# A scan, a router and eight experts on one core: a shorter prologue, an expert unit half a round earlier, and one unit fewer

## The chip, the core and the metric

The kernel runs on one core of a Trainium2 chip. The core has TensorE (matmuls and weight loads), VectorE, ScalarE, GpSimd and SyncE (which issues DMAs); in the rows they are PE and PEld, DVE, ACT, POOL and SP. Each engine works through its own queue in order and waits for others at semaphores. The metric is device time in microseconds. Three runs of the kernel before took 574.71 to 576.10 us, median 576.03.

## The reference, cut to what matters

```python
# x: [32, 256, 128]
def ssm(x):                                   # along the 256 positions
    Bx = einsum('bsi,ni->bsn', x, B_w)
    state = tanh(exp(-min(A, 10)) * state + Bx[:, t])      # t = 0 .. 255, one after the other
    return h @ Wo.T + bo
def moe(x):                                   # 8 experts, 2 for each of 8192 tokens
    logits = x @ gate_w.T; top_v, top_i = top_k(logits, 2); probs = softmax(top_v)
    for each expert e: acc += w_e * ((silu(x @ wg[e].T) * (x @ wu[e].T)) @ wd[e].T)   # inner size 512
x = x + layernorm(ssm(layernorm(x)))
out = x + layernorm(moe(layernorm(x)))
```

All of it is float32. Matrices of the experts are multiplied as a high and a low part (each float32 in a rounded form), three products in place of one.

## The kernel before, in words

**Tokens.** A tile is 128 tokens: 32 sequences at 4 positions. Four tiles are a group, so there are 64 tiles and 16 groups, and a group is 16 steps of the recurrence.

**The prologue.** Constants are made, small weights prepared, and the first four groups (`AHEAD`, L306) get their first normalisation (`ln1`): statistics on VectorE, a reciprocal root on GpSimd (a power of -0.5), three tiles applied by ScalarE and one by VectorE (L881, L1087), a transpose on TensorE and a copy back by ScalarE (L875). VectorE also centres the output bias `bo` and splits it into a high and a low part (L1105 to L1116).

**The rounds.** There are 22 rounds (`in_round(c, u)`), written out for each engine. Round c steps the recurrence through group c (c below 16): VectorE makes `drive` (L1226), ScalarE its tanh (L932), 16 times. Everything else is put between these steps at fixed places. A round has four quarters of four steps. In them the kernel treats: one late group of the first normalisation per quarter, until the groups have run out; the output projection of group c-1 (L789 adds the bias by two matmuls with one row each, high and low part; L793 multiplies); the second normalisation and the router of groups c-2 to c-5; the scatter of group c-5, eight indirect DMAs by GpSimd (L554) that put the rows of each token, first and second choice, at the place of their expert in `x_sorted`. The rows of the second choice are a copy of those of the first, made by VectorE (L1365). Rounds 2 to 7 also load, transpose and centre the experts' weights.

**Units.** A unit is 256 rows of one expert in `x_sorted`; there are `MT` = 72, and the work of a unit is the same whatever it holds. `turn_of(c, q)` says which unit a quarter of a round works on: two units in each round, a unit in two halves, the first one in round `R0` = 9. For each half m of a unit ScalarE copies the weights' high part (`part_high`, L925), VectorE takes the low part as the difference (`part_low`, L1149), TensorE multiplies gate and up (L664 to L666), ScalarE applies silu (L904), VectorE multiplies (L1125), and TensorE multiplies down one unit later (L692). Ahead of that the rows are loaded by SyncE (L453), transposed (L653) and split (L910, L1132). High and low parts have three buffers each (`WB`), and the high part of half m + 1 is copied in the quarter of half m.

**Tables.** Which expert and which rows a unit has comes from the counts of the router, in five tables. Table 0, for units 0 to 3, needs the first three groups; it is worked out in rounds 7 and 8 (`table_starts`, `table_holds`, `table_rows`, `table_made`).

**After the rounds.** Units 26 to 71 run alone (`alone`, and the loops from `FIRST_ALONE` on). In the same stretch GpSimd gathers the results of each token, group after group (L584, eight indirect DMAs), and adds the two choices (L592); two groups at a time get their squares from ScalarE (`SQUARES_AT`, L1044), their root from GpSimd (`POWERS`, L599), their last normalisation and sum from VectorE (`FINISH_AT`, L1505), and go out (`OUT_AT`). Groups 14 and 15 are finished behind the last unit, with `spread_one` and `finish_one`. A gather waits for the stores of the units that hold its tokens.

The order is written out by hand; no planner moves anything.

Of the kernel before, what the change touches and what calls it, by code (L numbers as in the profile page):

```python
# [25 lines left out]
ALU = mybir.AluOpType  # L26
# [33 lines left out]
def build(nc, x, A, B_w, Wo, bo, gate_w, w_gate, w_up, w_down, out):  # L60
# [13 lines left out]
    XB, YB, WB, PACK = 6, 2, 3, 4  # L74
# [5 lines left out]
    R0, UPR = 9, 2  # L80
# [4 lines left out]
    for f in range(NF - 1):  # L85
        assert FIRST[f + 1] <= 4 * COUNTED[f] - 7 and FIRST[f + 1] % PACK == 0
        assert UPR * (COUNTED[f + 1] + 6 - R0) <= FIRST[f + 1]
# [25 lines left out]
    assert all(m >= n + XB for m, n in zip(OUT_AT, FINISH_AT))  # L113

# [5 lines left out]
    with ctx:  # L120
# [15 lines left out]
        w_hi, w_lo = sb("w_hi", [P, WB, 512], F32R), sb("w_lo", [P, WB, 512], F32R)  # L136
# [19 lines left out]
        bo_sum = sb("bo_sum", [1, 1])  # L156
        bo_row = sb("bo_row", [1, D])
        bo_parts = sb("bo_parts", [1, 2, D], F32R)
        ones_r = sb("ones_r", [1, P], F32R)
# [132 lines left out]
        def unit_exists(n):  # L292

            return not isinstance(n, int) or 0 <= n < MT
# [11 lines left out]
        AHEAD = GPC  # L306
# [34 lines left out]
        def turn_of(c, q):  # L341

            return UPR * (c - R0) + q // 2 if c >= R0 else None
# [8 lines left out]
        TURNS = MT + 2  # L352
        FIRST_ALONE = UPR * (NG + LAST - R0)
# [14 lines left out]
        def _(sp):  # L368
            for c in range(NCH):
# [5 lines left out]
                if c == 0:  # L375
# [3 lines left out]
                    sp.dma_start(bo_row[:], bo.rearrange("(a d) -> a d", a=1)).then_inc(small_in, 16)  # L379
# [93 lines left out]
            for n in range(MT):  # L473
# [11 lines left out]
            for n in range(MT, MT + XB):  # L485
                store_rows(n - XB)
                if n in OUT_AT:
                    store_out(OUT_AT.index(n))
# [6 lines left out]
        def _(pool):  # L495
# [116 lines left out]
            powers(NG - 1)  # L612
# [7 lines left out]
        def _(pe):  # L620
# [21 lines left out]
            pe.wait_ge(bo_ok, 6)  # L642
# [16 lines left out]
            def glu(m, bank, which, done):  # L659
                for k in range(IC // 2):  # L660
                    acc = ps[:, bank, k * UR:(k + 1) * UR]
                    cols = slice((2 * k + which) * P, (2 * k + which + 1) * P)
                    hi, lo = w_hi[:, m % WB, cols], w_lo[:, m % WB, cols]
# [34 lines left out]
            def unit_starts(n):  # L698
# [6 lines left out]
                if n < MT and n % PACK == 0:  # L705
# [73 lines left out]
            def in_round(c, u):  # L779
                def late_transposes(j):  # L780
                    m, _ = stage(c, 4 * j)
                    if late(m - 2):
                        ln1(AHEAD + m - 2, m % 2)
                turn(turn_of(c, 0), 0)
                if valid(c - 1):
# [27 lines left out]
                if valid(c - 4):  # L813
# [3 lines left out]
                    if c >= R0:  # L817
# [15 lines left out]
                if table_at(c - 1) is not None and table_at(c - 1) < NF - 1:  # L833
                    table_rows(table_at(c - 1))
# [32 lines left out]
            for n in range(FIRST_ALONE, MT + 1):  # L867
# [4 lines left out]
        def _(act):  # L872
# [41 lines left out]
            def part_high(m):  # L914

                n = m // 2
                if unit_exists(n):
# [6 lines left out]
                    wait_for(act, u_mm, m - WB + 1)  # L924
                    act.copy(w_hi[:, m % WB, :], part_of(m, listed[n])).then_inc(part_hi, 1)  # L925

            def in_round(c, u):
                def step(s):
# [13 lines left out]
                    if n is not None:  # L942
                        half = s // 4 % 2
                        if n == 0 and half == 0 and part == 0:
                            xe_high(0)
                            part_high(0)
                        if part == 0:
                            part_high(2 * n + half + 1)
# [43 lines left out]

                def chances():
# [16 lines left out]
                step(4)  # L1010
                step(5)
                step(6)
# [33 lines left out]
            for n in range(FIRST_ALONE, MT):  # L1046
                xe_high(n + 1)
                part_high(2 * n + 1)
                silu(2 * n)
                part_high(2 * n + 2)  # L1050
# [5 lines left out]
            for g in range(2 * len(SQUARES_AT), NG):  # L1056
                squares(g)
# [3 lines left out]
        def _(dve):  # L1061
# [49 lines left out]
            dve.tensor_copy(ones_r[:], ones_f[0:1, :]).then_inc(bo_ok, 1)  # L1111
            dve.tensor_copy(bo_parts[:, 0, :], bo_row[:]).then_inc(bo_ok, 1)
# [472 lines left out]
```

## Time and profile before

| what | before |
|---|---|
| median of 3 runs | 576.03 us |
| profiled execution | 575.24 us, span 572.9 us |
| TensorE busy (matmuls) | 488.6 us (85%) |
| VectorE busy | 447.3 us (78%) |
| ScalarE busy | 340.9 us (60%) |
| GpSimd busy | 336.4 us (59%) |
| chain of waits, by engine | TensorE 54%, VectorE 21%, ScalarE 9%, issue 7%, GpSimd 2% |
| TensorE's granted clock, mean | 0.933 |

Busy shares are means over stages that have different limits, so the stretches of the section below are more telling than this table. Matmuls are pipelined and their ends modelled: a TensorE that is busy for a whole stretch is not thereby at its peak. In the chain of waits each piece is followed back to what released it.

### The profile page before, as it was taken

The numbers are of one execution on the slowest core, as the hardware profiler recorded it, in microseconds if no ns is written. First come the engines' busy times: TensorE is split into PE (matmuls) and PEld (weight loads), VectorE is DVE, ScalarE is ACT, GpSimd is POOL, SyncE is SP. The second block draws the span as 40 slices with busy tenths as digits, with TensorE's granted clock in tenths as the row PEclk, the third lists the DMA queues.
The fourth block names the chain that finished last, engine by engine and source line by source line (L and its number), as shares of the span: only waits on it lengthen the run. The fifth ranks groups of instructions, "written<-read, shape, count | busy, mean of one in ns | idle before, by whom it ended". The sixth has DMA issues, their size and how long they took to land.

```text
span 572.9 us, 14314 instructions
## 1 busy us (share of the span) xinstructions
PE 488.6 (85%) x3795; PEld 452.1 (79%) x3795; DVE 447.3 (78%) x1728; ACT 340.9 (60%) x1043; POOL 336.4 (59%) x342
## 2 busy tenths in 40 slices
PE   1478686749989899889999989999999999899992
PEld 1256464538878798779999989999999999899991
DVE  4688567767889789888988887777777787988885
ACT  2699877656667666666654344555455666555541
POOL 4233227773555655467767105777887747757762
PEclk9868789767989999899999999999999999999996
DMA  9605447556736554276778733333333323244334
GB/s 197 142 1 172 161 130 222 188 202 241 248 127 221 208 200 160 101 256 237 272 259 286 221 104 94 106 105 93 103 99 102 100 62 103 82 143 139 116 102 133
DMA packets 65600, 89.32 MB, mean 156 GB/s; under 512 B 8937, under 2 KB 39922, under 8 KB 65522
## 3 DMA queue, kind: packets, MB, share of 16 engines
q1 hardware_dynamic: 57330, 71.55, 39.3%
q0 software_dynamic: 8192, 16.86, 10.0%
q8 instruction: 33, 0.54, 0.4%
q14 instruction: 45, 0.37, 0.2%
HBM read 28.52 MB, written 59.85 MB: 154 GB/s over the span
## 4 chain that ended last, share of the span: by engine, by line
PE 54%; DVE 21%; ACT 9%; issue 7%; POOL 2%; DVEq 1%; DMA 1%; ACTq 1%; POOLq 0%; SPq 0%
PE ps L692 16%; PE ps L664 10%; PE ps L665 9%; PE ps L666 9%; DVE w_lo L1149 4%; DVE drive L1226 3%; DVE hidT L1125 2%; PE ps L653 2%; ACT w_hi L925 2%; PE ps L793 2%; ACT act_m L904 2%; ACT hid L932 2%; DVE st L1314 1%; POOL x_sorted L554 1%; PE ps L790 1%
## 5 line engine op out<-in xcount | busy, mean ns | idle before, releaser
L664 PE MATMUL ps<-xeT_hi,w_hi 128*128 128x256 f32 x576 | 180.1, 313 | 24.4 <-ACT act_m L904 11.8
L665 PE MATMUL ps<-xeT_lo,w_hi 128*128 128x256 f32 x576 | 165.0, 286 | 0.0
L666 PE MATMUL ps<-xeT_hi,w_lo 128*128 128x256 f32 x576 | 164.9, 286 | 0.0
L554 POOL DMA_INDIRECT x_sorted<-xr,pos x128 | 129.3, 1010 | 56.8 <-issue 34.0
L692 PE MATMUL ps<-Wd,hidT 128*128 x1152 | 153.4, 277 | 0.2
L692 PEld LDWEIGHTS ps<-Wd,hidT 128*128 128x128 f32 x1152 | 141.7, 193 | 1.2 <-issue 0.7
L664 PEld LDWEIGHTS ps<-xeT_hi,w_hi 128*128 128x128 f32 x576 | 111.5, 194 | 29.2 <-issue 20.8
L904 ACT ACTIVATE act_m<-ps 128x512 f32<-128x512 f32 x144 | 85.6, 595 | 77.2 <-PE ps L666 77.2
L1125 DVE TENSOR_TENSOR hidT<-act_m,ps 128x512 f32<-128x512 f32 x144 | 98.5, 684 | 39.1 <-ACT act_m L904 31.1
L1149 DVE TENSOR_TENSOR w_lo<-W,w_hi 128x512 fp32r<-128x512 f32 x144 | 107.5, 746 | 24.3 <-ACT w_hi L925 21.3
L665 PEld LDWEIGHTS ps<-xeT_lo,w_hi 128*128 128x128 f32 x576 | 111.7, 194 | 0.0
L666 PEld LDWEIGHTS ps<-xeT_hi,w_lo 128*128 128x128 f32 x576 | 111.2, 193 | 0.0
L584 POOL DMA_INDIRECT H<-y_sorted,pos x64 | 64.2, 1003 | 52.3 <-issue 47.1
L932 ACT ACTIVATE hid<-drive 128x32 f32<-128x32 f32 x256 | 58.6, 229 | 57.4 <-DVE drive L1226 55.4
L925 ACT CAST w_hi<-W 128x512 fp32r x144 | 89.0, 618 | 5.2 <-PE ps L666 3.0
L1226 DVE SCALAR_TENSOR_TENSOR drive<-hid,decay 128x32 f32<-128x32 f32 x255 | 63.4, 249 | 22.1 <-ACT hid L932 19.8
L910 ACT CAST xeT_hi<-ps 128x256 fp32r<-128x256 f32 x72 | 26.5, 369 | 55.2 <-PE ps L653 54.8
L566 POOL TENSOR_TENSOR rs<-ve,half 128x8 f32<-128x8 f32 (+1 forms) x17 | 28.4, 1673 | 47.2 <-DVE ve L1326 34.7
L535 POOL TENSOR_TENSOR rs<-ve,half 128x4 f32<-128x4 f32 x16 | 16.1, 1008 | 34.9 <-DVE ve L1080 34.9
L584 POOL DMA_INDIRECT hid<-y_sorted,pos x32 | 30.5, 953 | 9.8 <-issue 9.8
L584 POOL DMA_INDIRECT tmp<-y_sorted,pos x32 | 30.5, 952 | 9.8 <-issue 9.8
L1132 DVE TENSOR_TENSOR xeT_lo<-ps,xeT_hi 128x256 fp32r<-128x256 f32 x72 | 30.2, 419 | 7.3 <-ACT xeT_hi L910 7.1
(163 smaller groups left out, 704.6 us busy)
## 6 DMA issues: line engine op xcount, KB each, us to landing
y_sorted<-zero SPq DMA_DIRECT2D x64, 512.0 KB, 4.5
stage_in<-x_sorted SPq DMA_DIRECT2D x72, 129.0 KB, 2.4
y_sorted<-y_out SPq DMA_DIRECT2D x72, 128.0 KB
X<-in_L_attn_x_dram SPq DMA_DIRECT2D x16, 256.0 KB, 7.3
out_dram<-H SPq DMA_DIRECT2D x32, 128.0 KB
stage_in<-in_L_ffn_wg_dram SPq DMA_DIRECT2D x8, 256.0 KB, 4.5
stage_in<-in_L_ffn_wu_dram SPq DMA_DIRECT2D x8, 256.0 KB, 3.3
stage_in<-in_L_ffn_wd_dram SPq DMA_DIRECT2D x8, 256.0 KB, 3.1
```

The lines of the kernel that those rows point to most:

```text
L554: pool.indirect_dma_start(out=x_sorted, out_offset=bass.IndirectOffsetOnAxis(ap=pos[:, w, GT * g + k:GT * g + k + 1], axis=0), in_=xr[:, g ...
L584: pool.indirect_dma_start(out=to, out_offset=None, in_=y_sorted, in_offset=bass.IndirectOffsetOnAxis(ap=pos[:, w, GT * g + k:GT * g + k + ...
L664: pe.matmul(acc, hi, xeT_hi[:, m // 2 % 2, :], start=True, stop=False)
L665: pe.matmul(acc, hi, xeT_lo[:, m // 2 % 2, :], start=False, stop=False)
L666: last = pe.matmul(acc, lo, xeT_hi[:, m // 2 % 2, :], start=False, stop=True)
L692: last = pe.matmul(ps[:, y_bank(n), a * D:(a + 1) * D], hidT[:, at[0], at[1]:at[1] + P], Wd[:, bass.ds((listed[n] * IC + i) * D, D)], star ...
L904: act.activation(act_m[:, m % 2, :], ps[:, gate_bank(m), :], ACT.Silu).then_inc(silu_ok, 1)
L925: act.copy(w_hi[:, m % WB, :], part_of(m, listed[n])).then_inc(part_hi, 1)
L932: act.activation(hid[:, u, at_step(s):at_step(s) + NB], drive[:, s % 2, :], ACT.Tanh).then_inc(h_ok, 1)
L1125: dve.tensor_tensor(hidT[:, m % 4, :], act_m[:, m % 2, :], ps[:, up_bank(m), :], ALU.mult).then_inc(hid_ok, 1)
L1149: dve.tensor_tensor(w_lo[:, m % WB, :], part_of(m, listed[n]), w_hi[:, m % WB, :].bitcast(F32), ALU.subtract).then_inc(part_lo, 1)
L1226: dve.scalar_tensor_tensor(out=dst, in0=before, scalar=decay[:, 0:1], in1=hid[:, u, at_step(s):at_step(s) + NB], op0=ALU.mult, op1=ALU.add ...
```

## The change

- `AHEAD` goes from 4 to 2: two groups are normalised in front of the scan; the other fourteen follow in rounds 0 to 3, one per quarter, as before.
- `R0` goes from 9 to 8, and the units are shifted by half a round (`AHEAD_OF`): unit 0 takes the second half of round 8, and each later unit stands half a round earlier. Table 0 is worked out within round 7. The units left behind the rounds begin with 27.
- The last unit, 71, goes (`MU = MT - 1`): 16384 rows in eight experts fill at most 71 units of 256. One store of zeros takes the place of its store.
- The high parts have four buffers and are copied one quarter earlier, the low parts where they were.
- The copy of the second choice goes from VectorE, behind step 9, to ScalarE, behind step 5.
- The bias lies in two rows, the high part in one and the low part in the other, and one matmul with two rows adds it. To make it VectorE has two more instructions in the prologue.
- Squares, finishing and output of the groups are placed up to two units earlier; groups 12 and 13 are squared from unit 65 in place of 67 and finished in units 69 and 70 in place of behind the last unit; group 14's variances stand in front of the last output copy.

```diff
-    R0, UPR = 9, 2
+    R0, UPR = 8, 2
+    AHEAD_OF = UPR * R0 + 1
-    SQUARES_AT = (50, 52, 54, 56, 58, 62, 67)
-    FINISH_AT = (58, 60, 62, 64, 66, 69)
+    SQUARES_AT = (50, 52, 54, 56, 58, 62, 65)
+    FINISH_AT = (57, 59, 61, 63, 65, 67, 69)
-    OUT_AT = (64, 66, 68, 70, 74, 77)
+    OUT_AT = (63, 65, 67, 69, 71, 73, 76)
-    POWERS = {9: (0, 1), 10: (2, 3), 11: (4,), 13: (5,), NG - 1: (6,)}
+    POWERS = {9: (0, 1), 10: (2, 3), 11: (4,), 13: (5,), 14: (6,)}
-        AHEAD = GPC
+        AHEAD = 2
         def turn_of(c, q):
-            return UPR * (c - R0) + q // 2 if c >= R0 else None
+            n = UPR * c + q // 2 - AHEAD_OF
+            return n if n >= 0 else None
# TensorE, in_round
+                if table_at(c - 1) == 0:
+                    table_rows(0)
-                    for h in range(2):
-                        pe.matmul(tiles4(ps, 3 - u), ones_r[:], bo_parts[:, h:h + 1, :].broadcast_to([1, GT, D]),
-                                  start=h == 0, stop=False)
+                    pe.matmul(tiles4(ps, 3 - u), ones_r[:], bo_parts[:].broadcast_to([2, GT, D]), start=True, stop=False)
# ScalarE
-                    wait_for(act, u_mm, m - WB + 1)
-                    act.copy(w_hi[:, m % WB, :], part_of(m, listed[n])).then_inc(part_hi, 1)
+                    wait_for(act, u_mm, m - WH + 1)
+                    wait_for(act, part_lo, m - WH + 1)
+                    act.copy(w_hi[:, m % WH, :], part_of(m, listed[n])).then_inc(part_hi, 1)
                         if part == 0:
-                            part_high(2 * n + half + 1)
+                            part_high(2 * n + half + 2)
+                def second_rows():
+                    if valid(c - 4):
+                        g = c - 4
+                        act.wait_ge(l2_x, GT * (g + 1))
+                        act.copy(xr[:, g % 3, 1, :, 0:D], xr[:, g % 3, 0, :, 0:D]).then_inc(rows_ok, 1)
                 step(4)
+                if c == R0:
+                    part_high(0)
+                    part_high(1)
                 step(5)
+                second_rows()
# VectorE, in_round
+                if c == R0:
+                    part_low(0)
-                second_rows()
                 step(12)
                 add_x(2)
+                if table_at(c) == 0:
+                    table_holds(0, STEPS_OF[0])
                 step(15)
+                if table_at(c) == 0:
+                    table_made(0)
# VectorE, behind the rounds
+                if n == MU:
+                    dve.wait_ge(mixed, NG - 1)
+                    spread_one(NG - 2)
-            dve.wait_ge(mixed, NG - 1)
-            spread_one(NG - 2)
-            finish(len(FINISH_AT))
```

On VectorE, in the prologue, this is what followed the first group's root before (`st`, `mv` and `ve` are a group's statistics, `nmr` and `act_m` its normalisation):

```order
L1072 BN_STATS st<-X 128x6 x4
L1077 BN_AGGR mv<-st 128x2 x4
L1080 TENSOR_SCALAR ve<-mv 128x4
L1067 SCALAR_TENSOR_TENSOR nmr<-mv,rs 128x4
L1087 TENSOR_SCALAR act_m<-X,rs,nmr 128x128
L1072 BN_STATS st<-X 128x6 x4
L1077 BN_AGGR mv<-st 128x2 x4
```

And at the same place of the changed kernel:

```order
L1090 BN_STATS st<-X 128x6 x4
L1095 BN_AGGR mv<-st 128x2 x4
L1098 TENSOR_SCALAR ve<-mv 128x4
L1085 SCALAR_TENSOR_TENSOR nmr<-mv,rs 128x4
L1105 TENSOR_SCALAR act_m<-X,rs,nmr 128x128
L1118 TENSOR_SCALAR a_col<-a_col 128x1
L1120 COPY BwT<-ps 128x128
```

The statistics of the third group are gone from here; the small weights follow at once.

On ScalarE, in the second quarter of a round that works on units, before (`hid<-drive` is the tanh of a step, `w_hi` the high part, `act_m<-ps` silu, `xnT` the router's transposed input):

```order
L932 ACTIVATE hid<-drive 128x32 x2
L925 ISA
L925 COPY w_hi<-W 128x512
L932 ACTIVATE hid<-drive 128x32 x2
L904 ACTIVATE act_m<-ps 128x512
L932 ACTIVATE hid<-drive 128x32
L991 COPY xnT<-ps 128x512
```

And in the changed kernel:

```order
L939 ACTIVATE hid<-drive 128x32 x2
L932 ISA
L932 COPY w_hi<-W 128x512
L939 ACTIVATE hid<-drive 128x32
L1004 COPY xr<-xr 128x4x128
L939 ACTIVATE hid<-drive 128x32
L910 ACTIVATE act_m<-ps 128x512
L939 ACTIVATE hid<-drive 128x32
L997 COPY xnT<-ps 128x512
```

The second choice's copy (`xr<-xr`) now stands between two steps of the recurrence. The high part stands where it stood, but it is that of the next half but one.

On VectorE, at the end, before (`y_out` is a unit's output copy, `fst` to `fv` a group's variances, the last row the add of the last group's two choices):

```order
L1156 TENSOR_TENSOR y_out<-ps,stage_in 128x256 x2
L1533 BN_STATS fst<-H 128x6
L1535 BN_AGGR fmv<-fst 128x2
L1537 TENSOR_SCALAR fv<-fmv 128x1
L1539 TENSOR_SCALAR fv<-sq 128x3
L1505 SCALAR_TENSOR_TENSOR H<-H,fr,X 128x128 x8
L1554 TENSOR_TENSOR H<-H,tmp 128x512
```

And in the changed kernel:

```order
L1178 TENSOR_TENSOR y_out<-ps,stage_in 128x256
L1528 BN_STATS fst<-H 128x6
L1530 BN_AGGR fmv<-fst 128x2
L1532 TENSOR_SCALAR fv<-fmv 128x1
L1534 TENSOR_SCALAR fv<-sq 128x3
L1178 TENSOR_TENSOR y_out<-ps,stage_in 128x256
L1573 TENSOR_TENSOR H<-H,tmp 128x512
```

The eight instructions that finish groups 12 and 13 are no longer between group 14's variances and the last add.

## Rows read from the trace of the kernel before

**Rows 1.** Busy time by stretch: rounds 2, 3, 8, 9, 10 to 15, units alone.

```profile
core 0: us, PE busy (x) PEld busy (x) DVE busy (x) ACT busy (x) POOL busy (x), PEclk, DMA share, GB/s
42.90:56.00 13.10, 10.52 (x56) 8.51 (x54) 10.97 (x68) 12.45 (x45) 5.13 (x6) 0.79 0.52 165
56.00:67.00 11.00, 5.83 (x39) 4.41 (x38) 6.73 (x34) 9.89 (x38) 1.76 (x2) 0.93 0.50 158
113.00:125.40 12.40, 7.52 (x40) 5.45 (x38) 9.94 (x67) 7.19 (x31) 9.74 (x11) 0.65 0.40 136
125.40:147.40 22.00, 17.82 (x115) 16.06 (x116) 15.95 (x76) 13.78 (x45) 11.12 (x11) 0.73 0.79 281
147.40:251.40 104.00, 91.02 (x704) 82.72 (x703) 88.05 (x423) 67.01 (x244) 59.42 (x55) 0.95 0.51 177
340.70:553.20 212.50, 207.24 (x1767) 205.49 (x1767) 166.86 (x339) 118.04 (x294) 150.93 (x145) 1.00 0.35 100
```

**Rows 2.** Chain of waits, GpSimd in rounds 7 and 8: start, us, what.

```profile
105.21 1.68 POOL rs L566
...
116.98 1.68 POOL rs L566
```

**Rows 3.** List of waits, rounds 10 to 15: us in total, times, longest.

```profile
PE ps L664 <- ACT act_m L904: 10.8, 10, 2.6
DVE w_lo L1149 <- ACT w_hi L925: 10.3, 14, 1.6
```

**Rows 4.** Chain of waits, units alone.

```profile
438.16 0.89 PE ps L692 x8
...
443.03 0.89 PE ps L692 x8
```

**Rows 5.** Timeline at the end: start, us, engine, line, what, [idle before <-releaser].

```profile
545.23 1.27 POOL L592 TENSOR_TENSOR H<-H,tmp 128x512 f32<-128x512 f32 x1 [1.70 <-DMA tmp<-y_sorted,pos]
...
548.74 0.96 POOL L584 DMA_INDIRECT H<-y_sorted,pos  x1 [2.23 <-DMA y_sorted<-y_out]
...
557.80 0.94 POOL L584 DMA_INDIRECT tmp<-y_sorted,pos  x1 [0.30 <-issue]
...
564.75 0.69 DVE L1554 TENSOR_TENSOR H<-H,tmp 128x512 f32<-128x512 f32 x1
```

**Rows 6.** Timeline of the prologue, VectorE.

```profile
10.82 0.34 DVE L1087 TENSOR_SCALAR act_m<-X,rs,nmr 128x128 f32<-128x128 f32 x1
...
14.63 0.34 DVE L1087 TENSOR_SCALAR act_m<-X,rs,nmr 128x128 f32<-128x128 f32 x1
...
16.59 0.28 DVE L1114 TENSOR_TENSOR bo_parts<-bo_row,bo_parts 1x128 fp32r<-1x128 f32 x1
...
21.83 0.18 DVE L1221 COPY drive<-hid 128x32 f32<-128x32 f32 x1 [4.51 <-ACT hid L897]
```

**Rows 7.** Chain of waits, rounds 1 to 5, the bias matmuls.

```profile
31.20 1.22 PE ps L790 x2
...
78.60 0.72 PE ps L790 x2
```

**Rows 8.** Timeline of rounds 8 and 9.

```profile
120.19 0.46 DVE L1365 COPY xr<-xr 128x512 f32<-128x512 f32 x1
120.19 0.96 POOL L554 DMA_INDIRECT x_sorted<-xr,pos  x1 [0.30 <-issue]
120.45 0.38 SPq L453 DMA_DIRECT2D stage_in<-x_sorted  x1
...
122.99 0.66 PE L653 MATMUL ps<-ident,stage_in 128*128 128x128 f32 x2 [0.48 <-issue]
...
128.62 0.55 PE L664 MATMUL ps<-xeT_hi,w_hi 128*128 128x256 f32 x1 [4.97 <-DVE w_lo L1149]
```

**Rows 9.** Timeline at unit 65.

```profile
523.99 0.60 ACT L904 ACTIVATE act_m<-ps 128x512 f32<-128x512 f32 x1
...
527.37 1.30 POOL L592 TENSOR_TENSOR H<-H,hid 128x512 f32<-128x512 f32 x1
```

More of the change, by code:

```diff
@@ L73, in build @@
     MT = 2 * NTOK // UR + E
-    XB, YB, WB, PACK = 6, 2, 3, 4
+    MU = MT - 1
+    XB, YB, WH, WL, PACK = 6, 2, 4, 3, 4
     SPARE = E * CAP
@@ L155, in build @@
         a_col = sb("a_col", [P, 1])
[L156 to L159, printed above, removed]
+        bo_sum = sb("bo_sum", [2, 1])
+        bo_row, bo_low = sb("bo_row", [2, D]), sb("bo_low", [2, D])
+        bo_high, bo_parts = sb("bo_high", [2, D], F32R), sb("bo_parts", [2, 1, D], F32R)
+        ones_r = sb("ones_r", [2, P], F32R)
         BwT, WoT = sb("BwT", [P, P]), sb("WoT", [P, P])
@@ L292, in unit_exists @@
         def unit_exists(n):
-            return not isinstance(n, int) or 0 <= n < MT
+            return not isinstance(n, int) or 0 <= n < MU
         def in_rounds(eng, body):
@@ L350, in table_at @@
             return None
[L352 to L353 removed]
+        TURNS = MU + 2
+        FIRST_ALONE = UPR * (NG + LAST) - AHEAD_OF
         def gate_bank(m):
@@ L472, in _ @@
             sp.wait_ge(w_t, NW)
-            for n in range(MT):
+            for n in range(MU):
                 if n >= XB:
@@ L484, in _ @@
                     store_out(OUT_AT.index(n))
-            for n in range(MT, MT + XB):
+            for n in range(MU, MU + XB):
                 store_rows(n - XB)
+                if n == MU + XB - 1:
+                    sp.dma_start(y_sorted[ROWS - UR:ROWS, :].rearrange("(p a) d -> p (a d)", a=2), zero[:, 0:2 * D]
+                                 ).then_inc(y_st[MU % YB], 16)
                 if n in OUT_AT:
@@ L704, in unit_starts @@
                     t_x(0)
-                if n < MT and n % PACK == 0:
+                if n < MU and n % PACK == 0:
                     for j, e in enumerate(experts_of(pe, n // PACK)):
@@ L832, in in_round @@
                               start=True, stop=True).then_inc(cn_mm, 1)
-                if table_at(c - 1) is not None and table_at(c - 1) < NF - 1:
+                if table_at(c - 1) is not None and 0 < table_at(c - 1) < NF - 1:
                     table_rows(table_at(c - 1))
@@ L866, in _ @@
             pe.wait_ge(x1_ok, GT * NG)
-            for n in range(FIRST_ALONE, MT + 1):
+            for n in range(FIRST_ALONE, MU + 1):
                 alone(n)
@@ L1044, in squares @@
                     act.activation(xnT[:, at:at + P], H[:, j, :], ACT.Square, accum_out=sq[:, j:j + 1]).then_inc(f_sq, 1)
-            for n in range(FIRST_ALONE, MT):
+            for n in range(FIRST_ALONE, TURNS):
                 xe_high(n + 1)
-                part_high(2 * n + 1)
+                part_high(2 * n + 2)
                 silu(2 * n)
-                part_high(2 * n + 2)
+                part_high(2 * n + 3)
                 silu(2 * n + 1)
@@ L1054, in _ @@
                         squares(2 * SQUARES_AT.index(n - i) + i)
-            for g in range(2 * len(SQUARES_AT), NG):
-                squares(g)
+                if n == MU - 1:
+                    squares(NG - 2)
+            squares(NG - 1)
         @block.vector
@@ L1403, in in_round @@
                 one_hot()
-                if table_at(c - 1) is not None and table_at(c - 1) < NF - 1:
+                if table_at(c - 1) is not None and 0 < table_at(c - 1) < NF - 1:
                     table_holds(table_at(c - 1), STEPS_OF[table_at(c - 1)])
@@ L1424, in in_round @@
                 step(8)
-                if table_at(c - 1) is not None and table_at(c - 1) < NF - 1:
+                if table_at(c - 1) is not None and 0 < table_at(c - 1) < NF - 1:
                     table_made(table_at(c - 1))
@@ L1506, in finish, with spread_one, finish_one @@
                                                  in1=X[:, j, :], op0=ALU.mult, op1=ALU.add).then_inc(f_ok, 1)
+            def spread_one(g):
+                dve.bn_stats(fst[:, g, :], H[:, GT * g, :]).then_inc(f_st, 1)
+                dve.wait_ge(f_st, g + 1)
+                dve.bn_aggr(fmv[:, g, :], fst[:, g, :]).then_inc(f_mv, 1)
+                dve.wait_ge(f_mv, g + 1)
+                dve.tensor_scalar(fv[:, GT * g:GT * g + 1], fmv[:, g, 1:2], EPS, None, ALU.add).then_inc(f_ve, 1)
+                dve.wait_ge(f_sq, (GT - 1) * (g + 1))
+                dve.tensor_scalar(fv[:, GT * g + 1:GT * (g + 1)], sq[:, GT * g + 1:GT * (g + 1)], 1.0 / D, EPS,
+                                  ALU.mult, ALU.add).then_inc(f_ve, 1)
+            def finish_one(g):
+                dve.wait_ge(f_rs, NG // 2 + g - NG + 2)
+                for j in range(GT * g, GT * (g + 1)):
+                    dve.scalar_tensor_tensor(out=H[:, j, :], in0=H[:, j, :], scalar=fr[:, j:j + 1], in1=X[:, j, :],
+                                             op0=ALU.mult, op1=ALU.add).then_inc(f_ok, 1)
             for n in range(FIRST_ALONE, TURNS):
```

51 lines of the change are left out of this document (17 added, 34 removed).

## The prediction

> **What bounds the kernel now.** I cut the span at the beginning of rounds (every sixteenth tanh) and asked for the busy time of each engine in each stretch [rows 1]. The reader is to see four stages with four limits. Rounds 0 to 3 are ScalarE's: in round 2, which carries the early normalisation and the weights, it is busy 12.45 of 13.10 us. From round 5 to the middle of round 8 GpSimd sets the pace. The chain of waits runs through its reciprocal roots and its scatters, and two successive roots stand 116.98 - 105.21 = 11.77 us apart [rows 2], which is a round. Rounds 10 to 15 hold two expert units each and take 104.00 / 6 = 17.33 us. There no engine is full (VectorE 88.05, TensorE 91.02, ScalarE 67.01 of 104.00), because the recurrence makes them wait for each other in turn. The list of waits names the largest one of VectorE: the low weight part waits for ScalarE's high part, 10.3 us in 14 places, while TensorE's gate waits 10.8 us for silu [rows 3]. The stage after the scan is TensorE's. The chain there is matmul after matmul, one unit every 443.03 - 438.16 = 4.87 us [rows 4]; with all disturbances the stage takes 212.50 us for 42 units, 5.06 each [rows 1]. The end hangs on the last group's gather, issued from 548.74 to 558.74, and on VectorE, which comes to add its rows at 564.75 only [rows 5].
>
> The sums are made against the profiled execution, 575.24 us (span 572.9, the rest around it); the median of the three runs, 576.03, is 0.8 above it.
>
> **The prologue.** Groups 2 and 3 leave it. VectorE's last normalisation of group 0 starts at 10.82 and that of group 2 at 14.63, so two groups are 3.81 us. The output bias gets two more small instructions in the same queue, ahead of the last normalisation, each like the 0.28 of its neighbour. The scan, which started at 21.83, starts 3.81 - 0.5 = 3.3 us earlier [rows 6]; bounds -3.8 to -2.7.
>
> **The same two groups inside the scan.** They now occupy half of round 3. ScalarE is busy 9.89 of 11.00 us there, and 12.45 of 13.10 in round 2, with a full load of normalisation [rows 1]. Six more normalising instructions and a copy bring round 3 near round 2. The cost lies between 0 (if the weights' DMA sets round 3 anyway) and 2.1; I take +1.7, nearer to the full round.
>
> **One bias matmul in place of two.** The pair is on the chain in four of the early rounds, with 1.22 us the first time and 0.72 the last [rows 7]. Half a pair is 0.36 to 0.61, so 1.4 to 2.4 in all; I take -1.6, since round 2 is ScalarE's anyway. Later rounds have it beside VectorE's work, at nothing.
>
> **Unit 0 in round 8.** Rounds 8 and 9 took 12.40 + 22.00 = 34.40 us [rows 1]. Against 17.33, round 9 contains 4.67 us of start: TensorE's first gate waits 4.97 us [rows 8]. A unit adds (17.33 - 12.40) / 2 = 2.5 us to half a round. After the change round 8 is 12.40 + 2.5 + a start, and round 9 is a usual one. The start is not smaller: table 0 is ready a round earlier, but the rows of unit 0 need the scatter of the third group, and this ends right before the root at 116.98 [rows 2]. The load is then issued at 117 to 120 instead of 120.45, and its transposes come 2.5 us after it (122.99 now, [rows 8]), while the second half of round 8 wants them from its first step. ScalarE's queue stands at that copy, with eight tanh steps behind it. I put the start at 5.3: 20.2 + 17.3 = 37.5, so +3.1; bounds +1.5 (a start as in round 9, with the two first weight copies hidden in front of it) and +8 (four to five us more).
>
> **High parts two quarters ahead, second copy by ScalarE.** In rounds 9 to 15 (seven, round 9 now a usual one) VectorE loses the wait for the high part, 10.3 / 6 = 1.72 us a round [rows 3], and the second-choice copy, 0.46 [rows 8]: at most 2.2 a round. The other bound is 0, for what VectorE gains may be lost again at its next wait (tanh, silu). TensorE is busy 91.02 / 6 = 15.2 us a round, so a round can hardly fall below that. I take 1.25 a round, a little over half: 7 x 1.25 = -8.8, bounds 0 and -15. ScalarE has 37 of 104 us free for its new copy (0.60 is what its silu takes on as many elements, [rows 9]); it stands behind step 5 in the queue, where a tanh is late if the copy is not through. Without that cover it would cost 7 x 0.6 = 4. The added wait of the high part on an older low part is met two quarters before; behind it stand a tanh and silu.
>
> In front of this lies the scatter-bound stretch, and there a rule was to be weighed. The copy that leaves VectorE started at 120.19 together with a scatter of GpSimd that took 0.96 us, like those without a copy beside them [rows 8]; so I count nothing for rounds 5 to 8. The Trainium skill, page "SBUF — State Buffer", section "Who interferes with whom", says that such a copy of VectorE holds a port pair that GpSimd needs for writing the descriptors of its DMAs, and that the loser blocks for the whole instruction. By it every scatter-bound round would be shorter by up to one copy, 0.46 us, some 1.4 us in three rounds; by the row, nothing.
>
> **Units behind the scan.** One unit moves from there into round 8: -4.9 at the undisturbed pace. The prefetch takes little off the disturbances of 0.19 us a unit (8 us in all, bound -3): they lie where GpSimd's adds run beside VectorE's low parts; -0.6. Against it, ScalarE now squares groups 12 and 13 from unit 65. Its second silu of that unit starts at 523.99, but the add of group 12 runs from 527.37 to 528.67 [rows 9]: ScalarE stands for 4.1 us, with the next unit's input copy, weight copy and silu behind it. TensorE has most of a unit (4.87) of matmuls ready to cover it. Bounds 0 and +4.1, I take +1.0. Together +0.4.
>
> **The removed unit and the end.** Unit 71 is empty, and without it TensorE ends 4.87 us earlier. The finish of groups 12 and 13 moves into units 69 and 70, that of group 14's variances in front of the last output copy, so VectorE is free when the last gather lands: 558.74 + 1.70 (what the add at 545.23 waited for its gather, [rows 5]) = 560.4 in place of 564.75. The gain is 4.3, not 4.87, for the gather is late next. The moved root ahead of this gather takes 1.68 [rows 2] of the 2.23 that GpSimd waited for the stored unit [rows 5]. Bounds -4.9 and -2.
>
> **Sum.** -3.3 + 1.7 - 1.6 + 3.1 - 8.8 - 4.9 + 0.4 - 4.3 = -17.7, so 557.5 against 575.24; the median being 0.8 higher, I say 558.
>
> **Rivals.**
> *The rounds keep their length.* VectorE finds the next wait where the one for the high part was, and the new copy on ScalarE delays tanh. For it: TensorE's 10.8 us of waiting for silu, as large as the wait that goes [rows 3]. Against: ScalarE is free for a third of the time [rows 1]. The term of -8.8 becomes -1: 566.
> *The rounds fall to TensorE's limit.* -15 in place of -8.8: 552. For it: VectorE, without the copy, would be at 14.2 us a round. Against: two engines both near their limits seldom reach them.
> *The start in round 8 costs its upper bound,* since scatter, load and transposes stand in a row in front of eight tanh steps: +8 in place of +3.1: 563.
> *Slower: TensorE loses its clock behind the scan.* It was granted 1.00 there, the upper level of 2.4 GHz, and 0.73 on average in round 9, after an idle stretch of 4.97 us [rows 1, 8]. If the stop at unit 65 (or an earlier one of ScalarE) idles it long enough for the lower level, each unit run at 1.2 GHz costs 4.87 us more. From the fourth such unit on (18 / 4.87 = 3.7) the kernel is slower than before; with five it is 582. Against: the waits of this stage leave the clock at 1.00 now.
>
> **How the numbers follow.** Forecast 0.48, rounds that keep their length 0.20, rounds at the limit 0.18, dear start 0.10, clock 0.04. The first four are all faster by more than 0.3% (1.7 us, about what a measurement of this kernel can tell from no change); the clock case lies mostly above. Faster 0.95, same 0.01, slower 0.04. The range goes from 549 (rounds at the limit, and a prologue and end at their better bounds) to 567 (rounds unchanged, with a little more).
>
> **What would show it.** The first step of the recurrence near 18.5 us instead of 21.83; round 3 near 12.7; roots 11.8 us apart in rounds 6 and 7 as before; round 8 near 20 and round 9 near 17; the wait of the low part for the high part gone from the list and rounds 10 to 15 near 16.1; 44 units behind the scan at 4.87 to 5.06; the last add right after the gather lands, with the end 8 us behind it. I am wrong if rounds 10 to 15 stay above 17, if ScalarE's copy shows as the releaser of VectorE's steps, or if the granted clock behind the scan falls under 1.00.

## The result: 567.16 us in place of 575.37, less than half of the forecast gain

The changed kernel takes 567.16 us (median of 4 runs, 565.65 to 572.28), the kernel before 575.37 in the same comparison. The ratio is 0.9884, 95% interval 0.9844 to 0.9924: 8.2 us between the medians, 4 to 9 by the interval, where 18 were forecast; the range (549 to 567) is missed by 0.2. Run again later, it stands at 568.73 us and a ratio of 0.9871 (0.9819 to 0.9924). The profiled execution, from which the rows below come, is the fastest of the four: 565.65 us with a span of 563.9, against 575.24 and 572.9 before; TensorE's mean granted clock is 0.948.

First the busy time by stretch, as in [rows 1]: rounds 2, 3, 7, 8, 9, 10 to 15, then units 26 and 27, and units 28 to 69. The profile of the changed kernel:

```profile
core 0: us, PE busy (x) PEld busy (x) DVE busy (x) ACT busy (x) POOL busy (x), PEclk, DMA share, GB/s
39.70:52.50 12.80, 8.78 (x56) 7.09 (x54) 11.04 (x68) 12.44 (x45) 5.23 (x6) 0.90 0.52 169
52.50:65.30 12.80, 9.40 (x49) 7.30 (x48) 9.28 (x56) 12.46 (x45) 3.73 (x4) 0.79 0.41 122
98.00:112.30 14.30, 10.16 (x54) 8.04 (x54) 9.58 (x67) 9.36 (x37) 11.33 (x12) 0.65 0.63 191
112.30:130.90 18.60, 12.86 (x71) 10.47 (x71) 12.09 (x65) 12.28 (x41) 10.75 (x11) 0.72 0.76 270
130.90:146.50 15.60, 14.63 (x124) 13.30 (x123) 14.51 (x74) 12.15 (x42) 7.60 (x7) 1.00 0.41 141
146.50:244.20 97.70, 88.77 (x698) 80.61 (x697) 86.11 (x417) 70.28 (x250) 58.44 (x54) 0.97 0.56 192
311.40:329.90 18.50, 13.33 (x110) 12.61 (x111) 11.18 (x41) 5.14 (x11) 0.00 (x0) 0.91 0.59 194
329.90:545.80 215.90, 208.15 (x1766) 205.51 (x1766) 171.19 (x359) 117.30 (x293) 153.46 (x144) 1.00 0.37 104
```

And of the kernel before, round 7 and the same units 26 and 27, and 28 to 69:

```profile
101.00:113.00 12.00, 8.60 (x48) 6.64 (x47) 8.92 (x59) 8.64 (x36) 9.64 (x10) 0.77 0.64 202
325.50:338.10 12.60, 10.56 (x85) 9.76 (x85) 11.17 (x39) 5.29 (x11) 0.00 (x0) 1.00 0.56 181
338.10:550.80 212.70, 207.44 (x1769) 205.65 (x1768) 166.58 (x340) 118.03 (x294) 149.14 (x143) 1.00 0.35 100
```

The reader is to compare lengths. Rounds 10 to 15 are 6.3 us shorter. Units 26 and 27 take 18.50 us in place of 12.60, and TensorE, busy 10.56 of 12.60 before, is busy 13.33 of 18.50 at a granted clock of 0.91. A stretch of units is counted from the first silu of its first unit to that of the unit behind it. Laid along the span, forecast and measurement part most at one place:

| stretch of the program | forecast, us | measured, us |
|---|---|---|
| start of the scan | -3.3 | -2.8 |
| rounds 0 to 6 | +0.1 | -0.2 |
| rounds 7 to 9 (3.1 for the start, less 1.25 gained in round 9) | +1.8 | +2.1 |
| rounds 10 to 15 | -7.5 | -6.3 |
| from there to the start of unit 26, one unit fewer | -4.9 | -6.9 |
| **up to the start of unit 26** | **-13.8** | **-14.1** |
| units 26 and 27 | 0 | **+5.9** |
| units 28 to 69 | +0.4 | +3.2 |
| from the start of unit 70 to the end | -4.3 | -4.0 |
| **span** | **-17.7** | **-9.0** |

Up to unit 26 the sum is right within 0.3 us, though its rows are not: the rounds gain 1.2 us less than forecast, and the stretch behind them 2.0 more. That these cancel is luck. Then 5.9 us go in two units.

**What stops there.** SyncE's queue, in order. The columns are start, us, engine and line, what, count. First before, then the changed kernel, each at turn 28 of SyncE's loop over units: the load of a unit, the first two of the tail clears (zeros behind each expert's last row), two stores of zeros of 1 MB, and the store of unit 23.

```profile
314.83 0.37 SPq L453 DMA_DIRECT2D stage_in<-x_sorted  x1
319.17 1.45 SPq L434 DMA_DIRECT2D x_sorted<-zero  x2
320.66 0.43 SPq L398 DMA_DIRECT2D y_sorted<-zero  x1
321.14 1.33 SPq L402 DMA_DIRECT2D y_sorted<-zero  x1
323.83 0.36 SPq L461 DMA_DIRECT2D y_sorted<-y_out  x1
```

```profile
302.70 0.37 SPq L457 DMA_DIRECT2D stage_in<-x_sorted  x1
312.65 1.90 SPq L438 DMA_DIRECT2D x_sorted<-zero  x2
314.59 0.44 SPq L402 DMA_DIRECT2D y_sorted<-zero  x1
315.06 0.66 SPq L406 DMA_DIRECT2D y_sorted<-zero  x1
317.09 0.36 SPq L465 DMA_DIRECT2D y_sorted<-y_out  x1
```

The first tail clear must wait until the last scatter is done, since it writes into the same table. Before, 4.3 us lay between the load and this clear (314.83 to 319.17). Now SyncE comes to it half a round earlier, and the last scatter does not keep pace: 10.0 us (302.70 to 312.65). All that time the store of unit 23 stands behind it. The list of SyncE's waits names the wait (us in total, times, longest), first before, then in the changed kernel:

```profile
SPq L432 <- DMA x_sorted<-xr,pos: 2.8, 1, 2.8
```

```profile
SPq L436 <- DMA x_sorted<-xr,pos: 8.4, 1, 8.4
```

And this is who waits for that store, from the timeline of the changed kernel:

```profile
322.98 0.42 DVE L1178 TENSOR_TENSOR y_out<-ps,stage_in 128x256 f32<-128x256 f32 x1 [6.30 <-DMA y_sorted<-y_out]
323.54 0.33 SPq L465 DMA_DIRECT2D y_sorted<-y_out  x1
...
323.76 1.85 PE L698 MATMUL ps<-Wd,hidT 128*128 x8 [4.78 <-DVE y_out L1178]
```

VectorE's output copy two units on needs the buffer that the store empties. It waits 6.30 us, and TensorE's down matmul, which needs that copy's place, 4.78. The store was issued at 317.09 and let VectorE go at 322.98, 5.9 us later, with the two stores of 1 MB right ahead of it in the queue.

### The profile page after: what moved, and what is told of

Its sections match the earlier page's. It is cut to its first block and busy times, and to the rows that moved or that the text cites. A ratio compares the mean times of both kernels' runs of the same rounds, so it can differ in the third digit from the quotient of the medians.

```text
span 563.9 us, 14292 instructions
## 1 busy us (share of the span) xinstructions
PE 479.5 (85%) x3737; PEld 443.7 (79%) x3737; DVE 438.9 (78%) x1708; ACT 345.5 (61%) x1054; POOL 337.8 (60%) x342
## 5 line engine op out<-in xcount | busy, mean ns | idle before, releaser
L670 PE MATMUL ps<-xeT_hi,w_hi 128*128 128x256 f32 x568 | 176.4, 311 | 17.8 <-ACT act_m L910 7.8
L671 PE MATMUL ps<-xeT_lo,w_hi 128*128 128x256 f32 x568 | 161.6, 285 | 0.0
L672 PE MATMUL ps<-xeT_hi,w_lo 128*128 128x256 f32 x568 | 161.6, 284 | 0.0
L1147 DVE TENSOR_TENSOR hidT<-act_m,ps 128x512 f32<-128x512 f32 x142 | 97.4, 686 | 41.6 <-ACT act_m L910 36.5
L670 PEld LDWEIGHTS ps<-xeT_hi,w_hi 128*128 128x128 f32 x568 | 109.0, 192 | 22.7 <-issue 16.4
L671 PEld LDWEIGHTS ps<-xeT_lo,w_hi 128*128 128x128 f32 x568 | 109.2, 192 | 0.0
L672 PEld LDWEIGHTS ps<-xeT_hi,w_lo 128*128 128x128 f32 x568 | 108.7, 191 | 0.0
L932 ACT CAST w_hi<-W 128x512 fp32r x142 | 87.7, 618 | 9.9 <-issue 4.9
L939 ACT ACTIVATE hid<-drive 128x32 f32<-128x32 f32 x256 | 58.7, 229 | 40.5 <-DVE drive L1248 38.2
L1178 DVE TENSOR_TENSOR y_out<-ps,stage_in 128x256 f32<-128x256 f32 x71 | 29.8, 419 | 12.2 <-DMA y_sorted<-y_out 8.6
L591 POOL DMA_INDIRECT tmp<-y_sorted,pos x32 | 33.0, 1030 | 9.8 <-issue 9.8
```

What stands on the lines that cost most here:

```text
L591: pool.indirect_dma_start(out=to, out_offset=None, in_=y_sorted, in_offset=bass.IndirectOffsetOnAxis(ap=pos[:, w, GT * g + k:GT * g + k + ...
L670: pe.matmul(acc, hi, xeT_hi[:, m // 2 % 2, :], start=True, stop=False)
L671: pe.matmul(acc, hi, xeT_lo[:, m // 2 % 2, :], start=False, stop=False)
L672: last = pe.matmul(acc, lo, xeT_hi[:, m // 2 % 2, :], start=False, stop=True)
L932: act.copy(w_hi[:, m % WH, :], part_of(m, listed[n])).then_inc(part_hi, 1)
L939: act.activation(hid[:, u, at_step(s):at_step(s) + NB], drive[:, s % 2, :], ACT.Tanh).then_inc(h_ok, 1)
```

## The experiments

Two theories stood against each other after the result. A: the wait in SyncE's queue makes the stop. B: the stores of zeros in front of the held store make it, by their traffic. Beside this, parts of the change were undone or moved one by one; the single bias matmul, the unit that went and the order of the end were not.

**Tail clears later.** They begin one turn later, three to a turn, so that the store of unit 23 is ahead of them. (The loop that reads `TAILS` is not shown.)

```diff
-    TAILS_AT = 28
+    TAILS = {29: (0, 1, 2), 30: (3, 4, 5), 31: (6, 7)}
```

> The eight stores of zeros behind the experts' last rows move in SyncE's queue from its turns 28 to 31 to turns 29 to 31 (three, three, two). Theory A: what ate the gain is that SyncE waits there for the last scatter (from 302.7 to 312.7 us) with the store of unit 23 behind it, so that the output copy of unit 25 waits 6.3 us and TensorE's down matmul 4.8 us behind it. Then units 26 and 27 take 5 to 6.5 us each in place of 8.2 and 10.4, that wait goes, and the profiled time is 565.65 - 6 = about 560. Rival B: the store is late because two stores of 1 MB of zeros stand in front of it in the DMA queue (issued at 317.1, landed at 323); these stay where they are, the landing stays near 6 us, and at most 2 us are gained: 563.5 or more.

Measured: 563.45 us, ratio 0.9798 (0.9725 to 0.9872). Units 26 and 27 take 13.58 us in place of 18.52, and VectorE's wait for the store is gone. That is A's sign; the time itself lies 0.05 us under the bound set for B.

**Big zero stores early.** The two of 1 MB go to turns 22 and 24; the tail clears stay at 28.

```diff
+                if n < (len(clears) - NW // 3) // 2:
+                    clear(NW // 3 + 2 * n)
+                    clear(NW // 3 + 2 * n + 1)
+                if n in (22, 24):
+                    clear(len(clears) + (n - 22) // 2)
```

> Only the two 1 MB stores of zeros move, from SyncE's turn 28 to turns 22 and 24; the wait for the last scatter stays in front of the store of unit 23. Theory A: the store can still not be issued before about 315, so the output copy waits 3 us or more and at most 2 us are gained: 563.5 to 566. Rival B (the zeros ahead of it in the DMA queue): the store lands 2 to 2.5 us after its issue in place of 6, and 4 us are gained: 561.5.

Measured: 565.21 us, ratio 0.9823 (0.9745 to 0.9901), units 26 and 27 in 13.41 us. The time lies in the range set for A, but the stop is gone, as B has it. In SyncE's timeline the wait is still there:

```profile
306.57 0.38 SPq L457 DMA_DIRECT2D stage_in<-x_sorted  x1
316.02 1.44 SPq L438 DMA_DIRECT2D x_sorted<-zero  x2
318.23 0.33 SPq L465 DMA_DIRECT2D y_sorted<-y_out  x1
```

SyncE stands for 9.4 us here too, and nobody waits for the store of 318.23 in the end: VectorE's copy that needs its buffer starts at 320.01, 1.8 us behind the issue, without a wait. A as it was put is too narrow, and so is B: in this order the store is late by the wait, and its landing by the 2 MB in front of it; either alone is covered by VectorE's buffers.

**Both edits together.**

> Both moves together. Theory A: as the later tails alone, about 559.5 to 560. Rival B: as the early zeros alone or a little better, 561. If both causes count, this is 2 us or more below each of the two alone.

Measured: 562.74 us, ratio 0.9787 (0.9714 to 0.986); units 26 and 27 in 13.42 us. The two do not add up, as causes that only act together must not. By their times alone these three versions lie within 2.5 us of each other, and their intervals overlap that of the changed kernel. The length of units 26 and 27 is what tells: 18.0 to 20.3 us in all six profiles that keep the queue and unit 0 in round 8, and 13.4 to 13.6 in these three.

**Unit 0 in round 9 again,** with all the rest of the change. Its first weight parts are made in round 8. (Two more lines that move with it, for the low part and for a wait, are not shown.)

```diff
-    R0, UPR = 8, 2
-    AHEAD_OF = UPR * R0 + 1
+    R0, UPR = 9, 2
+    AHEAD_OF = UPR * R0
-                if c == R0:
+                if c == R0 - 1:
                     part_high(0)
                     part_high(1)
```

> Unit 0 starts in round 9 again, all else as changed (its weight parts are made in round 8). Theory A: rounds 7 to 9 take about 44.5 us in place of 48.5, one more unit stands behind the rounds (+4.9), and the stop at SyncE's wait for the last scatter (6 us) is gone, since all units are half a round later: about 560.5. Rival C: the stop has nothing to do with the half round (units 26 and 27 lose their time to the table work that VectorE does there): then the time is that of the change plus 0 to 1, 565 to 567, with 8 to 10 us for two units at the same place.

Measured: 559.27 us, ratio 0.9727 (0.9651 to 0.9804): the best of all. Rounds 7, 8, 9 and 10 to 15 in its profile:

```profile
100.00:113.10 13.10, 8.89 (x50) 6.76 (x49) 9.54 (x67) 9.15 (x36) 10.44 (x11) 0.76 0.66 189
113.10:124.80 11.70, 7.76 (x35) 5.51 (x34) 9.02 (x58) 8.57 (x35) 8.48 (x9) 0.50 0.49 162
124.80:142.70 17.90, 15.51 (x114) 14.04 (x115) 15.01 (x74) 13.27 (x44) 10.73 (x11) 0.87 0.85 306
142.70:238.00 95.30, 86.86 (x698) 79.11 (x697) 85.56 (x418) 70.22 (x250) 57.76 (x54) 0.98 0.56 196
```

Rounds 7 to 9 take 42.7 us, against 48.5 with unit 0 in round 8 and 46.4 before (42.7 to 43.9 in all four profiles with the start in round 9, 47.8 to 49.4 in the eight that have it in round 8 and the high parts two quarters ahead). So the early unit costs 5.8 us there, for the one unit that it saves behind the scan. Round 9 shows why: 17.9 us with a start in it, 2.0 more than a round of this profile (95.3 / 6 = 15.9); before, the start took 4.67. With the weight parts made a round ahead, a start in round 9 has become cheap; no run takes that edit alone, so that it is the reason is argued. In round 8 it is not: 18.60 is 11.70 plus half a round's unit, (15.9 - 11.7) / 2 = 2.1, plus 4.8. And the stop is gone as well, 12.14 us for units 26 and 27:

```profile
300.02 0.37 SPq L457 DMA_DIRECT2D stage_in<-x_sorted  x1
304.93 1.45 SPq L438 DMA_DIRECT2D x_sorted<-zero  x2
306.42 0.43 SPq L402 DMA_DIRECT2D y_sorted<-zero  x1
306.90 0.66 SPq L406 DMA_DIRECT2D y_sorted<-zero  x1
308.94 0.36 SPq L465 DMA_DIRECT2D y_sorted<-y_out  x1
```

Unit 26 begins at 311.4 us here as in the changed kernel. But the scan ends 6 us sooner (238.0 against 244.2), the last scatter with it by the time of the first tail clear (304.93 against 312.65), and SyncE's load and first tail clear are 4.9 us apart. Nothing in this queue was edited.

**The stop made again.** Unit 0 in round 9, and the tail clears two turns earlier: `TAILS_AT = 26`.

> Unit 0 starts in round 9 (as in the version at 559.3 us) and SyncE's tail clears begin two turns earlier, at 26 in place of 28. Theory (SyncE's in-order queue): the first tail clear is then issued behind the load of 289.9 us and holds the queue until the last scatter is done at about 304.9, so that the store behind it, issued at 293.4 in that version, goes out at about 306.5 and lands 2.5 to 4 later; two copies later VectorE waits for it and TensorE with it. The stop comes back in front of unit 26: units 24 to 26 together 4 to 9 us longer, 563 to 568 us. Rival (the stop hangs on something else that came with unit 0 in round 8, such as the parity of the units at the end of the scan): nothing stops, 559 us.

Measured: 572.84 us (median of ten runs), ratio 0.9938 (0.9896 to 0.9979); on this chip the version of the next experiment, without the early clears, took 560.29. Units 25 to 27 take 30.9 us in place of 18.9. The sign was right, the size not: 12 us, where 4 to 9 were expected.

```profile
290.36 0.37 SPq L457 DMA_DIRECT2D stage_in<-x_sorted  x1
305.48 1.44 SPq L438 DMA_DIRECT2D x_sorted<-zero  x2
306.95 0.98 SPq L397 DMA_DIRECT2D y_sorted<-zero  x2
309.32 0.36 SPq L465 DMA_DIRECT2D y_sorted<-y_out  x1
...
316.22 0.36 SPq L465 DMA_DIRECT2D y_sorted<-y_out  x1
```

```profile
DVE y_out L1178 <- DMA y_sorted<-y_out: 11.8, 3, 6.8
PE ps L698 <- DVE y_out L1178: 8.7, 2, 6.5
```

SyncE stands for 15.1 us, and VectorE now waits for three stores. In front of the first held one stand two stores of zeros of 0.5 MB, none of 1 MB, and it lets VectorE go 2.3 us after its issue (309.32 to 311.65), where the changed kernel needed 5.9. So this landing was quick: a wait that is long enough stops TensorE alone. That is what A needed, and with it the order of SyncE's queue is shown as the cause, made and unmade by edits of that queue alone.

**Unit 0 in round 9, tail clears later** (the first edit above, put on it).

> Unit 0 starts in round 9 and the tail clears come later, as in the experiment that won 4 us of them with unit 0 in round 8. Theory: in this order SyncE waits for the last scatter for 4.4 us only, and no copy of VectorE waits behind it, so nothing is left to win: 559 us, at most 0.5 below. Rival (the later tail clears are better by themselves, by less traffic beside the last rounds): 4 us less, 555 us.

Measured: 560.29 us (556.95 to 564.54), ratio 0.9724 (0.9656 to 0.9791). As the queue theory has it: without the stop the edit is worth nothing that can be measured: the version without it had a ratio of 0.9727.

**The changed kernel once more.**

> The changed kernel itself, once more, beside the versions with unit 0 in round 9 on the same chip. Both theories: 566 to 568 us, units 26 and 27 together near 18 us where they take 12.6 before the change. If they take 13 here, the stop of the first profile was a chance of that execution and not the order of SyncE's queue.

Measured: 568.73 us; units 26 and 27 take 19.84 us in its profile. The stop is no accident of one execution.

**High parts one quarter ahead again** (`half + 2` back to `half + 1` in the rounds, the same behind them, and only one part at the start; the four buffers stay).

> The changed kernel with the high parts copied one quarter ahead again, still with four buffers. Theory: the wait of the low part for the high part is back (about 1.7 us a round in rounds 10 to 14), and these rounds grow from 16.44 to about 17.1, with 4 to 6 us in all. Rival: the gain of these rounds came from the second choice's copy and the single bias matmul: 0 to 1 us.

Measured: 576.76 us, ratio 1.0034 (1.0001 to 1.0067). Without this part the whole change is worth nothing. The loss is larger than the 4 to 6 us expected. The list of waits in rounds 10 to 15, first with one quarter, then the changed kernel, to be held against [rows 3]:

```profile
PE ps L670 <- ACT act_m L910: 12.7, 14, 1.8
DVE w_lo L1170 <- ACT w_hi L932: 9.3, 12, 1.7
```

```profile
PE ps L670 <- ACT act_m L910: 6.1, 9, 1.3
DVE w_lo L1171 <- ACT w_hi L932: 3.5, 4, 1.1
```

VectorE's wait falls to 3.5 us and TensorE's for silu to 6.1; both are back with one quarter, and rounds 10 to 15 take 102.2 us in place of 97.7 (97.0 to 98.9 in the other profiles with unit 0 in round 8). Rounds 8 and 9 take 38.2 us; the others show 33.4 to 36.3 there, so how much of this belongs to the edit is open.

**Second choice copied by VectorE again.**

```diff
# ScalarE
-                second_rows()
# VectorE
+                second_rows()
                 step(10)
```

> The changed kernel with the copy of the second choice back on VectorE behind step 9. Theory: rounds 10 to 14, now 16.44 us each, grow by the copy's place in VectorE's queue, 0.35 us each, so 2 to 2.5 us in all in rounds 9 to 15; the scatter-bound rounds 5 to 7 stay as they are. Rival: VectorE only waits elsewhere, 0 to 0.5 us. By the lock of the port pair rounds 6 and 7 would grow by up to 0.46 us each.

Measured: 570.05 us, ratio 0.9887 (0.9847 to 0.9928), the same as the change. Rounds 10 to 15 take 98.9 us in place of 97.7, rounds 5 to 7 37.0 in place of 36.5. The 2 to 2.5 us expected of the copy in VectorE's queue are not there; the copy's engine decides nothing that the time shows.

**Four groups ahead again** (`AHEAD = GPC`).

> The changed kernel with four groups normalised in front of the scan again. Theory: the scan starts 3.3 to 3.8 us later (about 22.8 in place of 19.0 to 19.3), round 3 is 1.8 us shorter, and by the beginning of round 8 one to two us of the difference are left: 1 to 2 us slower in all. Rival: the weights' DMA and the scatters set the rounds 2 to 8 whatever comes before; then round 8 starts at the same 112 to 114 us and nothing is lost.

Measured: 570.47 us, ratio 0.9894 (0.9853 to 0.9936), the same as the change, where 1 to 2 us more were expected. The scan starts at 22.7 us in place of 19.3, round 3 takes 11.00 in place of 12.79, and round 8 begins at 114.6. In the other profiles with two groups ahead it begins between 112.3 and 116.9, so what is left of the earlier start is smaller than what one execution differs from the next in the rounds that load weights and scatter.

**Squares of groups 12 and 13 at unit 66 in place of 65,** in the changed kernel and with unit 0 in round 9.

> The changed kernel with the squares of groups 12 and 13 from unit 66 in place of 65, nothing else. Theory: units 65 and 66, which take 6.38 + 5.95 us, lose 1.0 to 1.3 us there because ScalarE stands before GpSimd's add of group 12; one unit later it does not: 11.2 us for the two, and 1 us less in all. Rival: the time is lost to GpSimd's adds beside VectorE's low parts, wherever the squares are: 12.3 us for the two and no gain.

> Unit 0 in round 9 and the squares of groups 12 and 13 one unit later, at 66. If the stop of ScalarE at unit 65 costs what units 65 to 68 showed (22.5 us with it, 21.8 with the squares at 66) and the end does not give it back: 558.7 us. If the later squares make VectorE or the last gather late by as much: 559.3 us, as without this edit.

Measured: 568.67 us, ratio 0.9855 (0.9811 to 0.99), and 559.89 us, ratio 0.9752 (0.9703 to 0.9802): no difference from the same versions with 65. The stop itself is real. In the changed kernel ScalarE's square, third row, waits for GpSimd's add, and TensorE follows it:

```profile
520.28 0.60 ACT L910 ACTIVATE act_m<-ps 128x512 f32<-128x512 f32 x1 [1.32 <-PE ps L672]
521.24 1.29 POOL L599 TENSOR_TENSOR H<-H,hid 128x512 f32<-128x512 f32 x1
522.56 0.31 ACT L1061 ACTIVATE xnT<-H 128x128 f32<-128x128 f32 x1 [1.69 <-POOL H L599]
...
526.05 0.19 PEld L670 LDWEIGHTS ps<-xeT_hi,w_hi 128*128 128x128 f32 x1 [1.85 <-ACT w_hi L932]
```

With unit 0 in round 9, moving it to 66 shortens units 65 to 68 from 22.26 to 21.10 us, and unit 70 begins 2.1 us sooner. But the end is GpSimd's: the add in front of its last root waits for a gather (533.61 in that profile, 534.04 with 65), and the last gather is issued at 546.52 against 546.60. What TensorE gains is lost there.

## Why the prediction was wrong

**The step that failed** is the one headed "Units behind the scan", with its "Together +0.4". It counted what moves past VectorE's, ScalarE's and GpSimd's work and left SyncE's queue out. The shift by half a round brings SyncE to the tail clear 12.1 us sooner (302.70 against 314.83), in a queue in which it waits for the last scatter, and that clear goes out only 6.5 us sooner (312.65 against 319.17). The slack of the store behind it was smaller than the 5.6 us of difference plus the slow landing. It is the largest miss: units 26 and 27 take 18.5 us where 12.6 were counted on. Some 5 us of the 5.9 are the stop, since the three versions with an edited queue take 13.4 to 13.6; the rest came over from unit 25, which takes 4.87 in place of 6.79. The row to read was in the trace: the wait of SyncE for the last scatter was 2.8 us in the list of waits of before, and the prediction did not ask for SyncE's queue behind the rounds.

The 3.2 us more in units 28 to 69 are another matter. The versions without the stop show 215.2 to 216.2 us there too, except where the squares are moved, so they come with the rest of the change. Units 65 to 69 took 27.96 us in place of 26.82: 1.1, the stop for the squares, forecast at 1.0; with the squares at unit 66 the whole stretch is 1.0 to 1.8 us shorter. The cause of the other 2 us stays open.

**The prologue**: -2.8 for -3.3. On VectorE of the changed kernel:

```profile
14.22 0.35 DVE L1105 TENSOR_SCALAR act_m<-X,rs,nmr 128x128 f32<-128x128 f32 x1
19.08 0.18 DVE L1243 COPY drive<-hid 128x32 f32<-128x32 f32 x1 [4.51 <-ACT hid L903]
```

The last normalisation starts at 14.22 (16.98 before) and the scan 2.75 us earlier than in [rows 6]. Against the 3.81 of the two groups 1.06 us are missing: 0.37 because the first normalisation itself starts later here (11.19 against 10.82), and some 0.7 for the longer bias work, not 0.5.

**Round 3**: +1.8 for +1.7, with ScalarE at 12.46 of 12.80 us, the full load that was expected. **Bias**: rounds 1 and 2 are 0.76 us shorter together, of which the 0.4 in round 1 come again in every profile. Rounds 0 to 6 as a whole agree with the two terms (-0.2 for +0.1), but that is luck of one execution: the other profiles with two groups ahead take 80.0 to 83.6 us for them, where this one takes 78.7.

**Unit 0 in round 8**: rounds 8 and 9 take 34.2 us, not the 36.3 that 37.5 and the gain in round 9 come to, but round 7, which now carries table 0, takes 14.30 in place of 12.00. The three together: +2.1 for +1.8. So the size was about right. What the prediction had wrong is what the start would cost if it stayed where it was: it reasoned that "the start is not smaller" in round 8 and compared with 4.67, while it is 2.0 in round 9 of the changed order. Moving the unit was a loss even without the stop: 562.74 us with both edits of the queue against 559.27 with unit 0 in round 9, measured together. In their profiles rounds 7 to 9 are 6.6 us longer and rounds 10 to 15 1.7, and 5.6 come back for the unit behind the scan. SyncE's queue takes some 5 more.

**Rounds**: 97.7 / 6 = 16.28 us against 17.33, 1.05 a round for the 1.25 taken, and 0.8 of it goes when the high part is put back. With unit 0 in round 9 a round takes 15.9, 1.45 less than before; why half a round of shift costs 0.4 a round is not shown. The unit saved behind the scan was priced at the undisturbed 4.87, but it goes from among units that take 6.2 each there (74.1 us for twelve before, 67.2 for eleven now). The rival in which rounds keep their length is refuted; TensorE's limit (15.2) was not reached.

**Second choice**: nothing was counted for the scatter-bound rounds, and moving the copy back changed rounds 5 to 7 by less than they differ between executions of one order (36.5 and 38.3 us in the two profiles of the changed kernel). The scatters themselves tell more: the eight of a group take 10.04, 9.87 and 9.89 us in rounds 5 to 7 before, with the copy on VectorE beside them, and 10.03, 9.88 and 9.87 in the changed kernel. The Trainium skill, page "SBUF — State Buffer", section "Who interferes with whom", lets such a copy and GpSimd's descriptor writing block each other for the whole instruction; an estimate from that and the copy's 0.46 us would make these rounds some 1.4 us shorter. The scatters of these traces do not show it.

**The end**: -4.0 for -4.3, by the steps forecast. The last add follows the landing of the last gather, and the end is 8 us behind it:

```profile
553.07 0.95 POOL L591 DMA_INDIRECT tmp<-y_sorted,pos  x1 [0.30 <-issue]
...
555.74 0.69 DVE L1573 TENSOR_TENSOR H<-H,tmp 128x512 f32<-128x512 f32 x1 [3.40 <-DMA tmp<-y_sorted,pos]
```

**The clock**: 1.00 behind unit 28, as before, but not behind the stop. TensorE stood for 4.78 us until 323.76, and then the granted clock was 0.73 on the mean:

```profile
323.60:329.90 6.30, 6.13 (x38) 6.02 (x39) 5.67 (x21) 1.45 (x3) 0.00 (x0) 0.73 0.34 111
```

The mean lies between the two levels, 2.4 and 1.2 GHz, so a good part of this stretch ran at the lower one. By an estimate from the mean, 0.27 of 6.3 us, up to 1.7 us of TensorE's loss come from there. In the version with later tail clears, without the stop, units 26 and 27 have 1.00. So the prediction's sign "if the granted clock behind the scan falls under 1.00" came true, for a short time, and by a stop of SyncE's queue where its rival had thought of ScalarE.

The miss in numbers, from the profiles: 5.9 + 3.2 - 0.4 = 8.7 us from unit 26 to 69, 0.3 at the end, 0.3 better up to unit 26 and 0.6 outside the span make the 8.1 between -17.7 and -9.6.

## What to carry to other kernels

When work is moved to an earlier time, go through every in-order queue that issues its DMAs and ask of each wait in it whether what is waited for moves as far; what stands behind that wait has only its buffers' slack. A prefetch that removes a start-up cost also changes what it is worth to start earlier: price a move against the kernel with the other edits in it, not against the kernel before. The version to keep is the change without its early unit, at 559.27 us (ratio 0.9727), 8 us below the changed kernel at 0.9884.

## What was not expected of the hardware

A store of 128 KB behind two stores of 1 MB in the same queue held its buffer for 5.9 us from issue (317.09 to 322.98); without them in front the store was through within 1.8 us (318.23 to 320.01), and the 9.4 us of wait of the same queue stopped nobody. And rounds 2 to 8 of one and the same order of work differ between executions: round 8 of the changed kernel begins at 112.3 us in one profile and at 116.5 in the other, so a gain below some 4 us in front of it can't be read from one profile.
